# GpSimd's order in a dilated-attention stage: weights and four chunks split ahead of the loop instead of behind it

**Profile.** How to read it: one execution, slowest core, us unless ns; L and a number is a source line. 1 busy time by engine, 2 the same in 40 slices (tenths; PEclk the granted TensorE clock), 3 DMA queues, 4 the chain that set the end, 5 groups by cost and what they waited for, 6 DMA issues and landing times. The chain is left out here.

```text
span 1523.1 us, 31019 instructions
## 1 busy us (share of the span) xinstructions
PE 1392.8 (91%) x9617; PEld 1080.5 (71%) x9650; DVE 814.6 (53%) x1574; ACT 777.1 (51%) x2986; POOL 615.2 (40%) x736
## 2 busy tenths in 40 slices
PE   7999999999999459999999999994389999999995
PEld 6888888888888347787778787773356666666663
DVE  5455544554455347777777777764533333333332
ACT  6665756576666137776767777771122222222221
POOL 2244454445446512322323232322635555555553
PEclk9999999999999779999999999996599999999998
DMA  7132232323332341212121212216885455555553
GB/s 262 63 104 83 90 124 100 100 83 112 116 103 76 132 144 56 76 62 76 62 77 61 83 61 77 71 54 179 189 203 94 95 97 97 94 88 96 94 91 61
DMA packets 73099, 151.69 MB, mean 100 GB/s; under 512 B 13424, under 2 KB 15088, under 8 KB 72688
## 3 DMA queue, kind: packets, MB, share of 16 engines
q0 software_dynamic: 32256, 79.78, 22.2%
q1 hardware_dynamic: 40816, 71.56, 14.2%
HBM read 81.81 MB, written 69.50 MB: 99 GB/s over the span
## 5 line engine op out<-in xcount | busy, mean ns | idle before, releaser
L653 ACT ACTIVATE b_probs<-b_bank,b_neg_max 128x128 f32<-128x128 f32 x512 | 179.8, 407 | 60.9 <-DVE b_neg_max L754 60.9
L247 ACT ACTIVATE a_probs<-a_bank,a_neg_max 128x64 f32<-128x64 f32 x512 | 154.1, 413 | 77.0 <-DVE a_neg_max L327 77.0
L1326 PE MATMUL d_bank<-halves,d_xg_T_hi 128*128 x576 | 188.2, 408 | 2.3 <-DVE d_xg_T_lo L1250 2.3
L1150 POOL DMA_INDIRECT out<-d_y,d_idx_out x72 | 116.0, 1612 | 139.3 <-DMA out<-d_y,d_idx_out 96.6
L580 POOL TENSOR_TENSOR b_rstd<-b_var,b_minus_half 128x1 f32<-128x1 f32 x64 | 35.2, 550 | 322.9 <-DVE b_var L713 320.1
L379 PE MATMUL a_bank<-a_x_hi,wqkv_hi 128*128 128x256 f32 x512 | 145.4, 284 | 11.0 <-DVE wqkv_lo L286 10.2
L1342 PE MATMUL d_bank<-weights_arena,d_hidden_T 128*128 x288 | 143.1, 620 | 7.8 <-issue 5.3
L379 PE MATMUL a_bank<-a_x_lo,wqkv_hi 128*128 128x256 f32 x512 | 145.1, 283 | 0.0
L379 PE MATMUL a_bank<-a_x_hi,wqkv_lo 128*128 128x256 f32 x512 | 145.0, 283 | 0.0
L247 ACT ACTIVATION_READ_ACCUMULATOR a_probs<-a_bank,a_neg_max 128x1 f32 x512 | 138.9, 306 | 0.0
L239 ACT ACTIVATE a_k_blk<-a_bank,a_bqk_sb 32x256 f32<-32x256 f32 x256 | 119.5, 467 | 31.5 <-PE a_bank L379 28.3
(11 more groups left out here) (198 smaller groups left out, 3562.3 us busy)
## 6 DMA issues: line engine op xcount, KB each, us to landing
halves<-halves_dram POOLq DMA_DIRECT2D x16, 1024.0 KB, 13.5
a_x_raw<-x_pairs SPq DMA_DIRECT2D x16, 512.0 KB, 4.1
weights_arena<-w POOLq DMA_DIRECT2D x32, 256.0 KB, 3.3
h_dram<-h_out SPq DMA_DIRECT2D x32, 256.0 KB, 2.0
h1b_dram<-a_h1b SPq DMA_DIRECT2D x32, 256.0 KB, 4.1
halves_dram<-chunk_hi POOLq DMA_DIRECT2D x32, 256.0 KB, 2.3
halves_dram<-chunk_lo POOLq DMA_DIRECT2D x32, 256.0 KB, 2.9
next_h<-h_dram SPq DMA_DIRECT2D x32, 256.0 KB, 2.8
```

Source lines behind the costliest of these rows:

```text
L247: last = nc.scalar.activation(probs[a][:, h, :], bank[2 * a + i][:, (h % 8) * SEG:(h % 8 + 1) * SEG], ACT.Exp, bias=neg_max[a][:, h:h + 1] ...
L653: last = nc.scalar.activation(probs[:, g, j, :], bank[g][:, j * P:(j + 1) * P], ACT.Exp, bias=neg_max[:, h:h + 1], accum_out=sums[:, h:h + 1])
L1150: pool.indirect_dma_start(out_dram, bass.IndirectOffsetOnAxis(idx_out[par][:, 0:1], 0), y[par][:], None, compute_op=ALU.add).then_inc(adde ...
L1326: last = nc.tensor.matmul(bank[2 + par][:], x[:, kt], w, start=n == 0, stop=n == 3 * KT - 1)
```

**Starting point.**

| what | before |
|---|---|
| time, median of 3 (lowest, highest) | 1530.68 us (1528.19, 1533.86) |
| the profiled execution: time, span | 1524.62 us, 1523.1 us |
| busy over the span: TensorE, VectorE, ScalarE, GpSimd | 91%, 53%, 51%, 40% |
| one round of the loop (85.22 to 116.21 us): TensorE busy, granted clock | 30.55 of 30.99 us, 1.00 |
| the same: GpSimd busy | 14.02 of 30.99 us |
| `split` of one pair on GpSimd: copy, difference | 1.04 us, 2.35 us |
| TensorE busy from 520.00 to 539.00 us | 0.00 us |
| first instruction of the causal stage on GpSimd | 538.99 us |
| granted clock of TensorE from 539.00 to 545.00 us | 0.50 |

**Computes.**

```python
h = dilated(x, Wqkv, b_qkv, Wout, b_out)              # 4096 rows x 512
h = h + attention(layernorm(h), Wq, bq, Wkv, bkv, Wo, bo)
h = h + experts(layernorm(h), router_w, w1, w2, w3)   # top 2 of 8

def dilated(x):
    qkv = einsum('bnld,ed->bnle', xs, Wqkv) + b_qkv
    attn = softmax(q @ k.T * scale)
    return einsum('bnld,ed->bnle', attn @ v, Wout) + b_out
```

**Modification.** Ahead of GpSimd's loop now stand the splits of the two attention weights and of chunks 0 to 3, in that order. In the loop, round p splits chunks 2p and 2p+1 instead of 2p-4 and 2p-3. The last round (p = 15) is written out behind the loop, with the last two chunks, and after it stand only the sums of bias of pairs 14 and 15. No other engine's program changes.

```diff
@@ -196,21 +196,26 @@
             pool.wait_ge(w_split, 4)
             load_chunk(0)
             pool.wait_ge(early_in, 16 * len(early_loads))
-            with pool.Fori(2, NPAIR) as p:
-                pool.wait_ge(v_full, 2 * p)
-                split(p)
-                add_bo(p - 2)
-                for k in range(2):
-                    split_chunk(2 * (p - 2) + k, True)
             for c in range(2):
                 raw, hi, lo = wb_parts[c]
                 pool.wait_ge(wb_in[c], 16)
                 pool.tensor_copy(hi, raw).then_inc(wb_hi_done, 1)
                 pool.wait_ge(wb_hi_done, c + 1)
                 pool.tensor_tensor(lo, raw, hi.bitcast(F32), ALU.subtract).then_inc(wb_split, 1)
+            for c in range(4):
+                split_chunk(c, True)
+            with pool.Fori(2, NPAIR - 1) as p:
+                pool.wait_ge(v_full, 2 * p)
+                split(p)
+                add_bo(p - 2)
+                for k in range(2):
+                    split_chunk(2 * p + k, True)
+            pool.wait_ge(v_full, 2 * (NPAIR - 1))
+            split(NPAIR - 1)
+            add_bo(NPAIR - 3)
+            for c in range(NTILE - 2, NTILE):
+                split_chunk(c, c < NTILE - 1)
             add_bo(NPAIR - 2)
-            for c in range(2 * (NPAIR - 2), NTILE):
-                split_chunk(c, c < NTILE - 1)
             add_bo(NPAIR - 1)
             pool.wait_ge(chunk_stored, 2 * 16 * NTILE)
```

**Estimate beforehand.** TensorE was taken to bound the dilated stage, with GpSimd last at its end. The end's -9.3 us and the head's +9 us sum to about 0, perhaps 1 to 3 us more for the clock: 1532 us, range 1527 to 1537.5.

**Outcome.** Change in run time: +0.2%.

The kernel with the change takes 1533.95 us (median of 20 runs, 1528.20 to 1537.75); the kernel before took 1530.79 us in as many runs. The ratio is 1.002, with a 95% interval of 1.0012 to 1.0029: about 3 us slower, 0.2%.

The account below looks back on a forecast made before the run.

Parts of the forecast that it names:

- The end gains 9.3 us: Dilated stage's end: without chunks behind the loop the last sum ends near 521.5 instead of 530.8, 9.3 us gained.
- The 8.2 us from the last sum to the next stage: Between the dilated stage's last sum of bias and the causal stage: these 8.2 us do not change.
- The wait of TensorE of about 9 us: Head: GpSimd splits the pair by 75.0 us, TensorE wants it at 65.7, so it waits about 9 us.
- The clock: Head: a gap of 9 us may take the granted clock to 0.50 for a while, costing 1 to 3 us more.
- Nothing is gained back in later rounds: Dilated stage's later rounds: they give nothing back, since TensorE has only 0.4 us of idle in each.
- two terms: Dilated stage's end and head: -9.3 us gained and about 9 us of waiting sum to about 0.

**Why the prediction was right.**

The change moved work of GpSimd from the end of the stage, where the next stage waited for it, to the head, where GpSimd had idle time but less than the work needs. The prediction said about 9 us lost there, 9.3 us gained at the end, and 1 to 3 us for the clock: no change, slightly to the slow side, 1532 us. Measured were 1533.95 us against 1530.79, a ratio of 1.002 (1.0012 to 1.0029); timed once more, the change took 1531.90 us, a ratio of 1.0006 (0.9994 to 1.0018). The main cause of the small loss: TensorE waits 10.5 us for the input pair of round 2, which GpSimd splits only behind two weights and four chunks, and then works some 3 us at half clock, which costs 1.4 to 1.5 us more; the end gives back 9.3 us. That is 10.5 + 1.5 - 9.3 = 2.7 us, and the dilated stage is 2.9 us longer in one trace of the change and 2.8 us in the other (508.65 us before, 511.56 and 511.49 with the change).

- The end gains 9.3 us because the last sum can start with its tile. Right: from the last tile to the end of the last sum it is 1.47 us, where it was 10.73, so 9.26 us. With the same head, but the old end, the kernel took 1542.54 us, and its dilated stage 9.4 us more than with the whole change. The 8.2 us from the last sum to the next stage stayed 8.19 us. With only two chunks ahead, so that TensorE does not wait, the dilated stage was 8.1 us shorter than before, since 1.0 us was lost again in the last round, where TensorE ran longer at half clock.
- The wait of TensorE of about 9 us (9.3 by its own working: the pair split at 75.0 us, wanted at 65.7). Right in kind, 1.2 us short in size: it measured 10.5. The weights took 10.8 us instead of the 10.0 us read at the stage's end, and the four chunks 27.7 us instead of 27.1; their distances were 7.1, 8.7 and 7.7 us. The 0.8 us of the weights fell on one pair of instructions, the copy and the difference of the second weight (1.50 and 2.72 us instead of 1.03 and 2.37), and the copy ran while VectorE scaled the probabilities of the softmax. That this is the reason was not tried. A duration read in one stretch need not hold where something else runs beside it.
- The clock. Right, inside the 1 to 3 us: 14 products at half speed. With 43 extra products in the gap, whose results nothing reads, the granted clock stayed at 1.00 and round 2 was 1.4 us shorter. The Trainium skill, "TensorE: Matmul & The Clock Gate", section "What's actually happening", says that TensorE falls to 1.2 GHz when idle and returns to 2.4 GHz after sustained work; the granted clock of 0.51 behind the gap and 1.00 after it agree.
- Nothing is gained back in later rounds. Right within 0.3 us: the delay at GpSimd's split ahead of round 3 was 11.6 us by the trace's clock, at the last tile 11.3.
- That it ends within 0.5% hung on the balance of two terms, not on their being small. Each alone is over 0.5%: the head alone makes the kernel slower by 0.78% (0.56 to 1.00), and the end alone, with a head that fits its gap, faster by 0.72% (0.51 to 0.93).

What the prediction did not ask is how much of the work the gap holds. With the weights and two chunks ahead TensorE does not wait (1520.09 us), a third chunk costs a wait of 2.4 us (1522.47 us), the fourth makes it 10.5 us. Nor did any chunk need the head: with the weights alone ahead and the last four chunks split while GpSimd waits for output tiles, the kernel took 1523.00 us. And the weights moved ahead by themselves gave nothing (1530.59 us), since GpSimd then waited 13.7 us for a tile at the place that they had left.

**What to carry to other kernels.**

Work that is moved out of a tail has to go into slack: add up the instructions and round trips that go in, and compare the sum with the time until another engine needs what stands behind them in the same list. Where the sum overruns, move only what fits, since the first part costs nothing and the last part costs all. A wait of the engine that bounds the stage can cost more than its length if its clock falls meanwhile.

**What the runs showed of the hardware.**

Of two instructions that each read two inputs from the on-chip memory, one on VectorE and GpSimd's difference, the one that began later ended late by about what the other still had to run. While GpSimd took the difference of the first weight (35.65 to 40.25 us), VectorE's scaling of the probabilities, 0.69 us otherwise, took 4.86 us and ended 0.55 us behind that difference; the next one, begun beside GpSimd's copy, took 1.30 (timeline of VectorE, kernel with the change):

```profile
35.94 4.86 DVE L321 TENSOR_TENSOR a_probs<-a_probs,a_recip 128x512 f32<-128x512 f32 x1
...
40.95 1.30 DVE L321 TENSOR_TENSOR a_probs<-a_probs,a_recip 128x512 f32<-128x512 f32 x1
...
47.48 0.69 DVE L321 TENSOR_TENSOR a_probs<-a_probs,a_recip 128x512 f32<-128x512 f32 x1
```

Every other profile with the weights ahead has one such scaling, of 4.51 to 5.15 us; with the weights in the last round instead, both took 0.69 us there. GpSimd's difference was not slowed (4.60 us, at the stage's end 4.56), except with three chunks ahead, where it began together with a scaling (at 36.13 us): there the scaling took 0.69 us, the difference 5.16, and the next scaling 4.87. It cost little: from GpSimd's first input split to its second it was 23.90 us with the weights alone ahead and 23.89 before, and 24.27 with the last chunks between the sums. The Trainium skill, "GPSIMD Engine Reference", section "1. Specifications", says that GpSimd shares its SBUF interfaces with VectorE, with contention where a VectorE instruction has two SBUF inputs; this trace agrees, for both inputs of that scaling lie there.

A shorter gap does not always spare the clock: after a wait of 2.42 us (weights and three chunks ahead) TensorE went on at 1.00; after one of 1.87 us (four chunks ahead, the weights in the last round) it ran some 1.1 us at full clock and then about 3 us at 0.50, and the round took 1.6 us longer than before. In the last round of the dilated stage the granted clock fell too, in the kernel before to 0.50 from 505 to 514 us, where TensorE had worked 1.83 of the 5 us ahead of that; with two chunks ahead it was at 0.50 from 501.9 to 513.9 us. What decides it was not tried.
